# Causal mask added by VectorE, and near-equal unit widths, in a latent-attention block

**Trace summary.** One profiled execution on the slowest core, in us unless ns is written; L12 is line 12 of the kernel. 1 busy time (PEld: TensorE's weight loads), 2 busy tenths in 40 slices (PEclk: granted clock), 3 DMA queues, 4 the chain that ended last, 5 costly groups with the idle time before them and its releaser, 6 DMA issues. The chain is left out here.

```text
span 1254.6 us, 22182 instructions
## 1 busy us (share of the span) xinstructions
PE 1180.7 (94%) x6874; PEld 867.9 (69%) x6874; DVE 775.0 (62%) x1671; ACT 730.0 (58%) x1888; POOL 589.2 (47%) x511
## 2 busy tenths in 40 slices
PE   5859999999999999999999999999999999599997
PEld 5737676767676767676767676767777776387886
DVE  3887565657575757575757575656566565466664
ACT  2637575757575757575757575756666666254221
POOL 2537474656565565655656474746565540100000
PEclk8879999999999999999999999999999999799999
DMA  9220010000000000000010101010101010550000
GB/s 264 68 70 1 2 33 15 19 17 17 17 17 17 17 17 17 17 17 21 13 30 4 34 0 34 0 34 0 34 0 34 0 34 1 179 191 1 18 17 33
DMA packets 23161, 42.36 MB, mean 34 GB/s; under 512 B 5920, under 2 KB 15776, under 8 KB 20704
## 3 DMA queue, kind: packets, MB, share of 16 engines
q1 hardware_dynamic: 22496, 39.16, 11.7%
q0 software_dynamic: 640, 2.88, 0.8%
HBM read 31.42 MB, written 10.62 MB: 34 GB/s over the span
## 5 line engine op out<-in xcount | busy, mean ns | idle before, releaser
L861 DVE TENSOR_REDUCE mx<-scores 128x1 f32<-128x512 f32 (+2 forms) x576 | 350.2, 619 | 161.6 <-PE scores L797 155.0
L937 ACT ACTIVATE prob<-scores,nm 128x512 f32<-128x512 f32 (+3 forms) x640 | 395.6, 626 | 88.2 <-DVE nm L864 78.1
L825 PE MATMUL work<-ident,prob 128*128 128x128 f32 x2176 | 327.4, 276 | 11.9 <-ACT prob L937 6.9
L825 PEld LDWEIGHTS work<-ident,prob 128*128 128x128 f32 x2176 | 258.5, 141 | 73.4 <-issue 19.2
L953 ACT ACTIVATE pt<-work 128x512 f32<-128x512 f32 (+2 forms) x320 | 179.3, 560 | 202.6 <-PE work L825 200.7
L793 PE MATMUL scores<-k_hi,q_hi 128*128 128x512 f32 (+3 forms) x640 | 273.5, 427 | 9.4 <-DVE q_lo L745 6.4
L797 PE MATMUL scores<-k_hi,q_lo 128*128 128x512 f32 (+3 forms) x640 | 253.3, 396 | 0.0
L813 PE MATMUL work<-pt,vals 128*64 128x512 f32 (+3 forms) x1280 | 247.8, 533 | 0.9 <-DVE pt L873 0.9
L733 POOL TENSOR_TENSOR yc<-y,cosr 64x512 f32<-64x512 f32 x60 | 77.0, 1283 | 336.7 <-ACT y L962 336.7
L794 PE MATMUL scores<-k_lo,q_hi 128*128 128x512 f32 (+3 forms) x640 | 233.8, 365 | 0.0
L813 PEld LDWEIGHTS work<-pt,vals 128*64 128x64 f32 x1280 | 100.9, 136 | 143.6 <-issue 130.7
(11 more groups left out here) (202 smaller groups left out, 1257.0 us busy)
## 6 DMA issues: line engine op xcount, KB each, us to landing
cosr<-rl_scratch SPq DMA_DIRECT2D x16, 512.0 KB, 4.7
ot_scratch<-sinr SPq DMA_DIRECT2D x16, 512.0 KB, 4.2
ot<-ot_scratch SPq DMA_DIRECT2D x16, 512.0 KB, 8.8
xs<-in_L_attn_x_dram SPq DMA_DIRECT2D x4, 512.0 KB, 14.7
xn<-in_L_attn_W_o_dram SPq DMA_DIRECT2D x1, 2048.0 KB, 8.3
x<-in_L_attn_x_dram SPq DMA_DIRECT2D x1, 2048.0 KB, 13.0
out_dram<-res SPq DMA_DIRECT2D x4, 512.0 KB, 2.9
z<-in_L_attn_W_dq_nope_dram POOLq DMA_DIRECT2D x1, 1024.0 KB, 7.2
```

The lines of the kernel that those rows point to most:

```text
L825: ins = pe.transpose(wbank[BANK[("t", v)]][:, k * P:(k + 1) * P], prob[:, v % SBANKS, k * P:(k + 1) * P], ident[:, :])
L861: dve.tensor_reduce(mx[:, i, k:k + 1], b, AX_X, ALU.max).then_inc(unit_max, 1)
L937: act.activation(prob[:, v % SBANKS, 0:n], sbank[v % SBANKS][:, 0:n], ACT.Exp, bias=nm[:, i:i + 1], accum_out=lsum[:, i, k:k + 1]).then_in ...
```

**Old kernel.**

- time, median of 3 runs: 1255.14 us (1254.93 to 1255.29)
- profiled execution: 1256.34 us, span 1254.6 us
- TensorE busy: 1180.7 us (94%)
- TensorE busy in 100:130, 300:330, 500:530, 700:730, 900:930 us: 30.0, 29.6, 29.2, 29.7, 29.8 us, granted clock 1.00
- VectorE / ScalarE / GpSimd busy: 775.0 / 730.0 / 589.2 us
- mask products (L796), whole kernel: 256
- first score products (L793) that wait for an exponential, 108:1040 us: 14, 2.9 us in total

**Computes.**

```python
scores = jnp.einsum('bhqd,bhkd->bhqk', query, key) * scale
causal = jnp.tril(jnp.ones((S, S), dtype=jnp.bool_))
scores = jnp.where(causal[None, None, :, :], scores, -1000000000.0)
attn = jax.nn.softmax(scores, axis=-1)
out = jnp.einsum('bhqk,bhkd->bhqd', attn, value)
out = out.transpose(0, 2, 1, 3).reshape(B, S, NH * VD)
return out @ W_o
```

**Change tried.** VectorE adds an f32 mask to the last 128 columns of a tile's last unit, in the score bank, and waits for that before it takes the unit's maximum; the mask product of TensorE, its bf16 operands and their preparation are gone. The number of units of each tile stays, but their widths in blocks are now as equal as can be, wider ones first: 5 blocks are cut 3 + 2 instead of 4 + 1, 9 are 3 + 3 + 3 instead of 4 + 4 + 1, 13 are 4 + 3 + 3 + 3 instead of 4 + 4 + 4 + 1.

```diff
+def blocks_of(i):
+
+    each, more = divmod(i + 1, UNITS[i])
+    return [each + (k < more) for k in range(UNITS[i])]
+
+
+BLOCKS = [n for i in range(NT) for n in blocks_of(i)]
+BLOCK0 = [sum(blocks_of(i)[:k]) for i in range(NT) for k in range(UNITS[i])]
+
+
 def width(v):
 
-    i = TILE_OF[v % NU]
-    return min(CH, (i + 1) * P - (v % NU - FIRST[i]) * CH)
+    return BLOCKS[v % NU] * P
...
             i, n = TILE_OF[v % NU], width(v) // P
-            j0, r = (v % NU - FIRST[i]) * TPC, i % TPC
+            j0, r = BLOCK0[v % NU], i % TPC
             return pt[(i // TPC) % 2][:, j0:j0 + n, r * P:(r + 1) * P]
...
-                b, k0 = sbank[u % SBANKS], (u - FIRST[i]) * CH
+                b, k0 = sbank[u % SBANKS], BLOCK0[u] * P
                 q, k = slice(i * P, (i + 1) * P), slice(k0, k0 + n)
                 pe.matmul(b[:, 0:n], q_hi[:, q], k_hi[:, k], start=True, stop=False)
                 pe.matmul(b[:, 0:n], q_hi[:, q], k_lo[:, k], start=False, stop=False)
-                if u == FIRST[i] + UNITS[i] - 1:
-                    pe.matmul(b[:, n - P:n], identb[:, :], maskb[:, :], start=False, stop=False)
                 pe.matmul(b[:, 0:n], q_lo[:, q], k_hi[:, k], start=False, stop=True).then_inc(scored, 1)
...
                 dve.wait_ge(scored, after(h, NU, v + 1))
+                if k == UNITS[i] - 1:
+                    dve.tensor_tensor(b[:, n - P:n], b[:, n - P:n], mask[:, :], ALU.add).then_inc(masked, 1)
+                    dve.wait_ge(masked, after(h, NT, i + 1 + NT * (v // NU)))
                 if UNITS[i] == 1:
                     dve.tensor_reduce(nm[:, i:i + 1], b, AX_X, ALU.max, negate=True).then_inc(max_ready, 1)
                     return
```

More of the change, by code:

```diff
@@ L9 @@
 F32R = mybir.dt.float32r
-BF16 = mybir.dt.bfloat16
 I32 = mybir.dt.int32
@@ L134, in adaln_block @@
         ident = alloc(whole, "ident", [P, P], F32)
-        identb = alloc(whole, "identb", [P, P], BF16)
-        maskb = alloc(whole, "maskb", [P, P], BF16)
+        mask = alloc(whole, "mask", [P, P], F32)
         mod = alloc(whole, "mod", [P, 12], F32)
@@ L181, in prepare @@
                        "w_mod", "ident_in", "mask_in", "cos_k", "sin_k"))
-    ident, identb, maskb, mod, eps, kvs = (g[k] for k in ("ident", "identb", "maskb", "mod", "eps", "kvs"))
+    ident, mask, mod, eps, kvs = (g[k] for k in ("ident", "mask", "mod", "eps", "kvs"))
     SA, CA = g["SA"], g["CA"]
@@ L232, in prepare @@
         sc = sb("sc", [P, 2])
-        mk32 = sb("mk32", [P, P])
         gt = sb("gt", [P, 2, 4])
@@ L256, in prepare @@
         s_x = [sem(f"s_x{c}") for c in range(NC)]
-        consts_ready = sem("consts_ready")
         wkn_ready = sem("wkn_ready")
@@ L307, in _ @@
             sp.dma_start(ident[:, :], ident_in).then_inc(s_small, 16)
-            sp.dma_start(mk32[:, :], mask_in).then_inc(s_small, 16)
+            sp.dma_start(mask[:, :], mask_in).then_inc(s_small, 16)
             sp.dma_start(qs[:, :], q_scale.rearrange("(p a) -> p a", a=1)).then_inc(s_small, 16)
@@ L367, in _ @@
             dve.wait_ge(s_small, 16 * 7)
-            did(dve.tensor_copy(identb[:, :], ident[:, :]))
-            did(dve.tensor_copy(maskb[:, :], mk32[:, :]), consts_ready)
             did(dve.tensor_scalar(qs[:, :], qs[:, :], SCORE_SCALE, None, ALU.mult))
@@ L660, in attend @@
     wq_hi, wq_lo, lsum = g["wq_hi"], g["wq_lo"], g["lsum"]
-    ident, identb, maskb = g["ident"], g["identb"], g["maskb"]
+    ident, mask = g["ident"], g["mask"]
     cosr, sinr, s_rot, rl_dram, ot_dram = g["cosr"], g["sinr"], g["s_rot"], g["rl_dram"], g["ot_dram"]
@@ L698, in attend @@
         scored = sem("scored")
+        masked = sem("masked")
         unit_max = sem("unit_max")
```

**Outcome.** New time over old: 1.0043, so close to no change.

The changed kernel takes 1261.16 us (median of 5 runs, 1259.31 to 1261.39) against 1255.14 us before, measured beside it (1254.53 to 1256.92): a ratio of 1.0043, 95% interval 1.0028 to 1.0058. It is slower by 5 to 6 us, where 1229 us was forecast. The span of the profiled execution is 1259.4 us.

A forecast was written before the change was run, and what follows sets the result against it. TensorE was taken to bound the attention loop. From 1255 us, 28 for mask products and 9 for widths came off, 10 for the addition at waits and 1 elsewhere were added: 1229 us, range 1216 to 1249.

The forecast's parts named there:

- TensorE sets the pace: Attention loop: TensorE busy 29.2 to 30.0 us per 30 us stretch, so removing its time shortens the kernel unless VectorE's step adds waits.
- The mask products cost 28 us: Masked units: each mask product delays the transposes by 0.11 us; removing all 256 gains 28 us.
- Equal widths gain 9 us: Tiles 4, 8 and 12: a lone 128-column block pays 0.06 us too much; 144 products fewer gain 9 us.
- The addition takes 0.33 us: VectorE, between each tile's last score and maximum: 0.29 us for 128x128 in a score bank, about 0.04 us for its wait.
- 29 waits of the loop: TensorE waits for an exponential 15 times at one line, 14 at the scores; the full 0.33 us delay there costs 10 us.
- hardly anything elsewhere: Outside the 29 waits of the loop, slack was taken to hold but for 1 us.
- The strongest way to slower: Slack used up at most tiles: 0.25 us new wait at 192 tiles, 48 us back, about 1266 us; slower overall 0.10.

**Why the prediction was wrong.**

**The main cause of the measured outcome** is the delay that the addition puts between the last scores of a tile and its exponentials. With the addition left out, and no mask applied, the kernel took 1234.4 us; the changed kernel took 1261.2 us. So the addition costs 27 us, more than the whole gain of about 21 us from the widths and the lost mask products together. It is the place that costs: a reduction of VectorE's of 0.3 us, in the addition's place ahead of the maximum, took the kernel without a mask to 1260.0 us, and behind the maximum only to 1239.1 us. At tile 14 the changed kernel's first exponential starts 1.49 us behind the last score product instead of 1.15 us, and the next score product into the bank that it frees starts 2.32 us instead of 1.99 us behind it: nearly all of the delay reaches TensorE. VectorE's time alone, with the reduction behind the maximum, is worth 4.7 us of the 27. Against the kernel without a mask the changed one loses 1.60 us a head, at six places: 0.34 us there, 0.93 us at three places where TensorE now waits for VectorE's moves, the rest in steps of up to 0.20 us.

The forecast missed by 32 us, in three terms: the addition cost 27 us instead of 11, taking out the mask products gained 16 us instead of 28, and the widths gained 5 us instead of 9.

Point by point:

- *TensorE sets the pace, so TensorE time that is removed shortens the kernel.* Half right. TensorE was busy 97 to 100% in stretches of the loop, and that was taken to mean a queue of work that never runs dry. Yet by the estimate from start-to-start times 3.5 of 61.3 us a head were waits already (1.5 by the lowest of three such estimates), where the gaps show 0.8. The busy share of TensorE says little on slack, as busy spans overlap. The Trainium skill ("Trainium Kernel Development and Optimization", section Best Practices) says to judge the distance to the roofline by utilisation of the multipliers and by the busy share of weight loads, not by that of the matmuls. In the trace before the matmuls were busy 94% of the whole span, the weight loads 69%; no run here shows how well the second measures the distance.
- *The mask products cost 28 us.* The size was right by the estimate: with equal widths, a head without its waits takes 57.56 us with the mask product and 55.79 us with no mask, 1.77 us or 28 us over 16 heads. But taking them out alone gained only 16 us (1250.6 to 1234.4 us). At the start of a head, between two blocks of transposes, ScalarE's move, copy and exponential set a stretch of 2.85 us with and without the mask products; there TensorE's wait grew from 0.34 to 0.67 us, which loses 5 us by itself. Most of the other 7 us went at the first two units of tile 12, 0.41 us a head. That removed TensorE time turns into waits without any new VectorE step was not in the prediction.
- *Equal widths gain 9 us, as a product of 128 columns takes as long as one of 256.* The sign was right, the size too large and the reason mostly wrong: alone they gained 5 us, but the scores of the three tiles that lose a lone block became shorter by 0.1 us a head and not by 0.54. Behind transposes, and behind the mask product, a product of 128 columns is the faster one, 0.14 us to the next start against 0.20. Some 4 us of the 5 are a wait at tile 14 that became shorter by 0.24 us a head, which nobody had forecast: that the size came within 4 us is in part luck.
- *The addition takes 0.33 us.* Right: 0.29 us, and 0.34 us from its start to the maximum's.
- *It costs that much at 29 waits of the loop and hardly anything elsewhere, 11 us in all.* This is the step that failed; the cost was 27 us. One full delay of 0.33 us a head is 5.3 us over 16 heads, so the addition costs as much as five of them a head, where two had been counted. Two errors made it. The waits seen in the profile were taken as the places where the addition counts, and at neither of the two it did: the one at the transposes at the start of a head grew from 0.34 to 0.67 us without any addition as well, and the one at tile 14's last scores is the same with and without it (0.57 us from the transposes to the scores, 0.80 before). And "hardly anything elsewhere" was a guess, while all of the cost lies elsewhere, above all at the last scores of tile 5 and the first of tiles 10, 14 and 15, where the profile before shows no wait.
- *The strongest way to slower: slack is used up at most tiles.* That was the mechanism in kind, at about half the strength given: 27 us where it put 48 and the forecast 11, with slack used up at six places of a head and not at twelve. It was given too little weight.

The two parts do not add up either. VectorE's mask with the old widths took 1256.6 us (a ratio of 1.0009, 1.0000 to 1.0019), equal widths with the mask product 1250.6 us, both together 1261.2 us. Equal widths gain 5 us beside a mask product and lose about 5 us beside the addition. One likely reason is that the last unit of tiles 4, 8 and 12 had a short maximum (282 ns for 128 columns), and now a longer one (412 ns for 256 columns, 552 for 384) lies behind the addition. By place, moving the mask to VectorE costs more with equal widths than with the old ones around tiles 4 and 5 (0.34 us a head), at tile 8 (0.18), tile 10 (0.10) and tile 12 (0.13). That fits, but the reason is only argued, as no run undid the widths of those tiles alone.

**What to carry to other kernels.**

Work moved from the busiest engine to an idle one is not free if it lies between two steps of a chain that the busiest engine waits for: ask for the slack of the chain before and after the saving, since the saving shortens it too. A wait that the profile shows is not yet a place where a new step counts: here the step made neither of the two counted ones longer. Read TensorE's slack from start to start, not from its busy share or from the gaps between its spans. Before such a move, put a dummy step of the same duration in the new place: here it told the cost to within 1.1 us of the real one.

**What the runs showed of the hardware.**

- Behind another score product, a score product of 128 columns is no faster than one of 256: 0.12 us from its start to the next for both, where 384 columns take 0.18 us and 512 take 0.23 us (kernel before). Right behind the transposes it is faster: 0.14 us for 128 columns, 0.20 for 256, 0.26 for 384 and 0.31 for 512. Durations hide this: 306, 321, 407 and 461 ns in the mean for the first product of a unit, both places mixed.
- The mask product itself let the next product start after 0.04 us, but that one then took as long as behind transposes: 0.31 us to the next start for 512 columns and 0.14 us for 128. So a mask product cost about 0.12 us, and 0.07 us beside 128 columns.
- An addition on VectorE with both inputs in SBUF was stretched while GpSimd worked: 224 columns took 373 ns at the least, 394 in the median, 1478 at the most and 640 in the mean; a reduction of 144 columns with one input took 283 to 305 ns beside the same GpSimd work, whose operations last about 1.28 us each. Of the 256 additions, the 107 that met no GpSimd operation took 373 to 394 ns, and all 107 that took over 450 ns met one. The Trainium skill ("SBUF — State Buffer", section SBUF: two separate sides) says that VectorE and GpSimd share a pair of SBUF ports as an exclusive lock, for a VectorE operation with two SBUF inputs against a GpSimd operation that reads SBUF, and that the one that comes second waits for the whole of the other's instruction. The trace agrees: the longest took 1.1 us more than the shortest, nearly one GpSimd operation. The mask addition, with one input in a score bank, took 280 to 300 ns and showed none of it.
